# Opening the engines' region of a fused WKV and expert-FFN kernel without GpSimd's drain at its end

## The chip, the cores and the metric

The kernel runs on one core of a Trainium2 chip. The metric is device microseconds of one execution, and several executions are summed up by their median. Beside the time of an execution stands its span: the time from the first to the last instruction of the program that the profile of that execution recorded. The execution's time is a little longer than its span.

## The reference

There are 64 sequences of 64 tokens with 256 channels, in float32. The first layer normalises `x`, runs a decaying recurrence with the normalised `x` as keys and a second input as values, and adds the result to `x`. The second layer sends every token to its best one of 8 experts and adds what the expert gives, weighted. Cut to what matters:

```python
def step(carry, kv_t):                      # the recurrence, for each token of a sequence
    p, q, o = carry
    kt, vt = kv_t
    no = jnp.maximum(o, u + kt)
    A = jnp.exp(o - no); E = jnp.exp(u + kt - no)
    y = (A * p + E * vt) / (A * q + E)
    ...

x = x + wkv(w, u, layernorm(x), ctx)
h = layernorm(x).reshape(-1, 256)
top_vals, top_idx = jax.lax.top_k(h @ router_w.T, 2)
expert, weight = top_idx[:, 0], softmax(top_vals)[:, 0]
out = down_w[expert] @ (silu(gate_w[expert] @ h) * (up_w[expert] @ h))
x = x + weight * out
```

## The kernel before

The kernel has three stages. In the first, 4096 tokens go through the recurrence in 8 blocks of 512 tokens, pipelined over all five engines, and every block's rows are stored to a scratch array in DRAM. In the second, the tokens are sorted by expert into 39 tiles of 128 tokens. In the third, each tile is gathered from the scratch array, run through its expert's two matmuls, and scattered to the output `out`.

All of it stands in one function, `build`, and there is no scheduler: each engine's program is written out by hand in a function of its own, decorated with the engine (`@blk.sync`, `@blk.gpsimd`, `@blk.scalar`, `@blk.tensor`, `@blk.vector`), and the engines wait for one another on semaphores alone. The five functions belong to one region, the object `blk`, which line 313 opens and which closes at the end of the `with` block that begins in line 73. So the profile puts the instructions of the closing on line 73 (L73), and those of a like barrier at the program's opening on line 1120 (L1120), where the program is created.

```python
 73      with ctx:
...
313          blk = ctx.enter_context(nc.Block())
```

Only GpSimd (POOL in the profile) issues the gathers and scatters of the third stage. It runs its gathers 7 tiles ahead of its scatters, and its last instructions are scatters. Each scatter waits until the vector engine has made its tile `ob` (L1080), and adds 16 to one of four semaphores `put_out` when its data has landed:

```python
445              def scatter(n):
446                  wait(pool, ob_ready[n % 4], n // 4 + 1)
447                  pool.indirect_dma_start(
448                      out=out, out_offset=bass.IndirectOffsetOnAxis(ap=put_id[:, n:n + 1], axis=0),
...
450                      .then_inc(put_out[n % 4], 16)
```

SyncE (SP) issues the loads and stores of the first stage. Its last instructions wait for the landing of all 39 scatters. They go through the helper `wait`, so the profile shows them on its line, L86:

```python
363              for k in range(4):
364                  wait(sp, put_out[k], 16 * len(range(k, TILES, 4)))
```

After its function each engine branches to the closing of the region, which the framework makes. There, every engine has a DRAIN instruction, and a barrier joins the five: PE, DVE, ACT and SP each add one to a semaphore `gather` as part of their drain, GpSimd drains, waits until `gather` is 4, and adds to a semaphore `release`, for which the other four wait. With that the program ends.

Of the kernel before, what the change touches and what calls it, by code (L numbers as in the profile page):

```python
# [68 lines left out]
def build(nc, x, x_t, ctx_t, w, u, router, gate_up_t, down_t, consts, out):  # L69


    ctx = ExitStack()
    with ctx:  # L73
# [236 lines left out]

            return a.rearrange("p (s t) -> p s t", t=T)

        blk = ctx.enter_context(nc.Block())


        @blk.sync
# [809 lines left out]
```

## Time and profile before

| | us |
|---|---|
| median of 3 executions | 228.37 (227.07 to 229.68) |
| the profiled execution's own time | 227.52 |
| span of the profiled execution | 225.1 |
| time of the profiled execution outside its span | 2.4 |

Times in the profile count from the first instruction of the program. PE is the tensor engine's matmul part and PEld its loading of weights, DVE the vector engine, ACT the scalar engine, POOL GpSimd, SP SyncE. A name with a q behind it (POOLq, SPq) is the sequencer of that engine: the part that takes instructions in order and runs waits, branches, drains and semaphore instructions. These are not counted as busy time, so the views of busy time don't show them; the view of one source line does, with the start of the first and of the last instruction of each kind and its duration in nanoseconds.

### The profile page before, as it was taken

The numbers are of one execution on the slowest core, as the hardware profiler recorded it, in microseconds if no ns is written. First come the engines' busy times: TensorE is split into PE (matmuls) and PEld (weight loads), VectorE is DVE, ScalarE is ACT, GpSimd is POOL, SyncE is SP. The second block draws the span as 40 slices with busy tenths as digits, with TensorE's granted clock in tenths as the row PEclk, the third lists the DMA queues.
The fourth block names the chain that finished last, engine by engine and source line by source line (L and its number), as shares of the span: only waits on it lengthen the run. The fifth ranks groups of instructions, "written<-read, shape, count | busy, mean of one in ns | idle before, by whom it ended". The sixth has DMA issues, their size and how long they took to land.

```text
span 225.1 us, 3706 instructions
## 1 busy us (share of the span) xinstructions
PE 174.8 (78%) x824; PEld 124.8 (55%) x825; DVE 165.1 (73%) x511; ACT 103.1 (46%) x271; POOL 145.3 (65%) x144
## 2 busy tenths in 40 slices
PE   0349789689798988603189999999999999999930
PEld 0233475556667548402146777777777776776720
DVE  3897999999999798799436667666777676666620
ACT  2578679596967973238023323232323232232200
POOL 1294997978888672051471777777777777777550
PEclk9999999696978898555559999999999999999985
DMA  6688669497875854032041233333332333333200
GB/s 200 200 278 297 219 202 314 125 339 206 302 245 170 253 149 140 4 113 84 24 119 51 71 96 100 106 93 102 104 95 73 107 108 95 106 94 77 73 11 0
DMA packets 20727, 31.19 MB, mean 139 GB/s; under 512 B 2558, under 2 KB 14342, under 8 KB 20712
## 3 DMA queue, kind: packets, MB, share of 16 engines
q1 hardware_dynamic: 16520, 21.27, 29.1%
q0 software_dynamic: 3744, 9.51, 14.4%
q10 hardware_dynamic: 448, 0.23, 0.4%
q8 instruction: 6, 0.10, 0.2%
q14 instruction: 9, 0.07, 0.1%
HBM read 22.45 MB, written 9.47 MB: 142 GB/s over the span
## 4 chain that ended last, share of the span: by engine, by line
DVE 30%; PE 25%; issue 16%; POOL 15%; DMA 6%; ACT 4%; POOLq 1%; SPq 1%; DVEq 0%; ACTq 0%
POOL shared L441 10%; PE bank L770 8%; DVE sv L884 6%; POOL out L447 5%; DVE sk L884 5%; DMA shared<-x_rows,get_id 5%; DVE six L864 4%; PE bank L790 3%; PE bank L659 3%; DVE six L922 3%; PE bank L674 2%; DVE yt L894 2%; PE bank L684 2%; PE bank L746 2%; PE bank L696 2%
## 5 line engine op out<-in xcount | busy, mean ns | idle before, releaser
L770 PE MATMUL bank<-wgu,ngt 128*128 x156 | 54.9, 476 | 0.1
L447 POOL DMA_INDIRECT out<-ob,put_id x39 | 39.8, 1021 | 18.8 <-issue 11.6
L441 POOL DMA_INDIRECT shared<-x_rows,get_id x39 | 38.1, 978 | 19.3 <-issue 9.4
L790 PE MATMUL bank<-wdn,hht 88*128 x156 | 40.1, 380 | 0.0
L1051 DVE TENSOR_SCALAR ng<-shared 128x256 f32 (+1 forms) x39 | 18.9, 484 | 20.5 <-DMA shared<-x_rows,get_id 20.2
L618 ACT ACTIVATE ngt<-bank 128x256 f32<-128x256 f32 x39 | 15.0, 384 | 41.1 <-PE bank L746 41.0
L770 PEld LDWEIGHTS bank<-wgu,ngt 128*128 128x128 f32 x156 | 27.6, 196 | 9.9 <-issue 1.9
L696 PE MATMUL bank<-kc,shared 128*128 128x128 f32 x64 | 13.5, 379 | 20.3 <-ACT shared L548 20.3
L625 ACT ACTIVATE sg<-bank 128x176 f32<-128x176 f32 x39 | 12.4, 318 | 35.0 <-PE bank L770 35.0
L790 PEld LDWEIGHTS bank<-wdn,hht 88*128 88x128 f32 x156 | 26.5, 190 | 2.4 <-issue 0.2
L1062 DVE TENSOR_TENSOR hh<-bank,sg 128x176 f32<-128x176 f32 x39 | 13.1, 335 | 16.6 <-ACT sg L625 16.4
L376 POOL TENSOR_TENSOR ev<-shared 128x512 f32<-128x512 f32 x16 | 20.0, 1276 | 5.6 <-ACT shared L494 5.6
L696 PEld LDWEIGHTS bank<-kc,shared 128*128 128x128 f32 x64 | 10.6, 194 | 22.4 <-ACT shared L548 14.0
L388 POOL TENSOR_TENSOR x2t<-yt,shared 128x512 f32<-128x512 f32 x15 | 18.8, 1272 | 4.7 <-DVE yt L894 4.5
L746 PE MATMUL bank<-kc,ng 128*128 128x128 f32 x78 | 15.9, 286 | 6.3 <-DVE ng L1051 6.3
L684 PE MATMUL bank<-ev,diag 128*128 128x512 f32 x32 | 19.4, 692 | 1.0 <-DVE rwt L855 1.0
L398 POOL TENSOR_TENSOR eb<-eb,sk 128x504 f32<-128x504 f32 x16 | 19.8, 1262 | 0.0
L1080 DVE SCALAR_TENSOR_TENSOR ob<-bank,wt,shared 128x256 f32<-128x256 f32 x39 | 18.4, 473 | 1.1 <-PE bank L790 0.9
L884 DVE TENSOR_TENSOR_SCAN sv<-bank,ev 128x512 f32<-128x512 f32 x16 | 18.6, 1202 | 0.0
L884 DVE TENSOR_TENSOR_SCAN sk<-bank,shared 128x512 f32<-128x512 f32 x16 | 18.5, 1197 | 0.0
L659 PEld LDWEIGHTS bank<-rwt,x2t 128*128 128x128 f32 x128 | 16.6, 203 | 3.3 <-issue 3.3
L474 ACT ACTIVATE row<-bank 128x512 f32<-128x512 f32 x16 | 9.5, 595 | 17.8 <-PE bank L674 17.8
(102 smaller groups left out, 299.3 us busy)
## 6 DMA issues: line engine op xcount, KB each, us to landing
x_rows<-row SPq DMA_DIRECT2D x8, 532.0 KB, 3.9
shared<-ctx_t SPq DMA_DIRECT2D x8, 512.0 KB, 5.5
shared<-x_t SPq DMA_DIRECT2D x8, 512.0 KB, 4.6
shared<-x SPq DMA_DIRECT2D x7, 512.0 KB, 3.5
wgu<-gate_up_t SPq DMA_DIRECT2D x8, 352.0 KB, 6.0
wdn<-down_t SPq DMA_DIRECT2D x8, 176.0 KB
shared<-x_rows,get_id POOLq DMA_INDIRECT x39, 2.8
out<-ob,put_id POOLq DMA_INDIRECT x39, 2.5
```

The source lines that it names most:

```text
L376: nc.gpsimd.tensor_tensor(ev[h][:, g, :], ek[h][:, g, :], vt[h][:, g, :], ALU.mult).then_inc(ev_ready[h], 1)
L398: nc.gpsimd.tensor_tensor(now, now, by_seq(sk[h][:, g, :])[:, :, 0:T - 1], ALU.add)\
L441: pool.indirect_dma_start(out=xg[:, n, :], out_offset=None, in_=scratch, in_offset=bass.IndirectOffsetOnAxis(ap=get_id[:, n:n + 1], axis=0 ...
L447: pool.indirect_dma_start(out=out, out_offset=bass.IndirectOffsetOnAxis(ap=put_id[:, n:n + 1], axis=0), in_=ob[n % 4][:, :], in_offset=Non ...
L659: last = nc.tensor.matmul(logit_ps[:, j, :], x2t[h][:, g, j * P:(j + 1) * P], rwt[:, g, :], start=(g == 0), stop=(g == G - 1))
L684: nc.tensor.matmul(num_ps[g][:, :], diag[:, g, :], ev[h][:, g, :], start=True, stop=False)
L696: last = nc.tensor.transpose(kt_ps[g][:, j * P:(j + 1) * P], xn[h][:, j, g * P:(g + 1) * P], ident)
L746: last = nc.tensor.transpose(ngt_ps[k % 2][:, g * P:(g + 1) * P], ng[k][:, g * P:(g + 1) * P], ident)
L770: last = nc.tensor.matmul(gu_ps[k % 2][:, 0:2 * I], ngt[k][:, g, :], wgu_flat[:, g, bass.ds(at, 2 * I)], start=(g == 0), stop=(g == G - 1))
L790: last = nc.tensor.matmul(o_ps[k % 2][:, 0:C], hht[k][:, a, :], wdn_flat[:, a, bass.ds(at, C)], start=(a == 0), stop=(a == 1))
L884: vec.tensor_tensor_scan(state[h][:, g, :], decay_ps[g][:, :], data[h][:, g, :], 0.0, ALU.mult, ALU.add).then_inc(done[h], 1)
L1051: vec.tensor_scalar(ng[k][:, :], xt_[:, 0:C], xt_[:, MEAN:MEAN + 1], xt_[:, RSTD:RSTD + 1], ALU.subtract, ALU.mult).then_inc(ng_ready[k], 1)
```

## The change

The region is opened with an option that leaves out GpSimd's DRAIN at its closing.

```diff
-        blk = ctx.enter_context(nc.Block())
+        blk = ctx.enter_context(nc.Block(no_gpsimd_drain=True))
```

In the program as built, all five engines have the same instructions in the same order up to their branch to the closing. In the closing GpSimd's DRAIN is gone. PE, DVE, ACT and SP keep theirs, but these no longer touch a semaphore: a semaphore instruction behind each adds one to `gather` in its place, one instruction more for each of these engines. GpSimd's wait for `gather` to be 4, its `release`, and the waits for it are as before. The semaphores that SP waits for in line 364 are as before too.

## Rows read from the trace of the kernel before

**Rows 1.** Page, part 2: busy tenths of the span in 40 slices.
```profile
PE   0349789689798988603189999999999999999930
DVE  3897999999999798799436667666777676666620
ACT  2578679596967973238023323232323232232200
POOL 1294997978888672051471777777777777777550
```

**Rows 2.** Busy time of each engine between 219.5 and 225.1 us.
```profile
core 0: us, PE busy (x) PEld busy (x) DVE busy (x) ACT busy (x) POOL busy (x), PEclk, DMA share, GB/s
219.50:225.10 5.60, 0.00 (x0) 0.00 (x0) 0.00 (x0) 0.00 (x0) 0.00 (x0) 0.50 0.00 0
```

**Rows 3.** Timeline of the end: start, duration, engine, line, what [idle before].
```profile
214.83 0.98 POOL L447 DMA_INDIRECT out<-ob,put_id  x1 [1.29 <-DVE ob L1080]
...
215.71 0.48 DVE L1080 SCALAR_TENSOR_TENSOR ob<-bank,wt,shared 128x256 f32<-128x256 f32 x1 [0.38 <-PE bank L790]
216.13 0.98 POOL L447 DMA_INDIRECT out<-ob,put_id  x1 [0.32 <-issue]
217.41 0.99 POOL L447 DMA_INDIRECT out<-ob,put_id  x1 [0.30 <-issue]
```

**Rows 4.** Chain that ended last, its end: start, duration, what.
```profile
216.26 0.51 issue
216.76 1.64 POOLq L73
```

**Rows 5.** Line 73, the closing: count, ns min/median/max, first and last start.
```profile
L73 POOLq EVENT_SEMAPHORE  x2: 17/17/17, 224.9 to 225.0; - x2
L73 ACTq DRAIN  x1: 436/436/436, 212.5 to 212.5; - x1
L73 PEldq DRAIN  x1: 975/975/975, 214.7 to 214.7; - x1
L73 DVEq DRAIN  x1: 524/524/524, 215.7 to 215.7; - x1
L73 POOLq DRAIN  x1: 8090/8090/8090, 216.8 to 216.8; - x1
L73 SPq COMPARE_BRANCH  x1: 33/33/33, 219.7 to 219.7; - x1
L73 SPq DRAIN  x1: 7/7/7, 219.8 to 219.8; - x1
L73 SPq EVENT_SEMAPHORE  x1: 17/17/17, 225.0 to 225.0; - x1
...
L73 PEldq EVENT_SEMAPHORE  x1: 51/51/51, 225.0 to 225.0; - x1
```

**Rows 6.** Line 86 on SP: its waits, columns as in rows 5.
```profile
L86 SPq EVENT_SEMAPHORE  x16: 17/17/28, 15.4 to 219.6; - x16
```

**Rows 7.** Waits of SP: line, whom it waited for, us, times, longest.
```profile
SPq L73 <- PEq L73: 5.2, 1, 5.2
```

**Rows 8.** Instructions on `out`, the scatters.
```profile
L447 POOL DMA_INDIRECT out<-ob,put_id x39: 985/1019/1140, 124.4 to 217.4; - x39
...
DMA to landing us min/median/max: 2.1/2.5/3.2
```

**Rows 9.** Line 1120, the opening, columns as in rows 5.
```profile
L1120 POOLq DRAIN  x1: 176/176/176, 0.3 to 0.3; - x1
L1120 PEldq DRAIN  x1: 8/8/8, 0.4 to 0.4; - x1
```

## Prediction

> **What bounds the kernel now.** The change touches only the closing, so the question is what the last microseconds are made of. I began with the busy tenths in slices. A slice is 5.6 us, and in the last one every engine shows 0 [rows 1]. The stretch from 219.5 us to the end confirms it: 5.6 us in which no engine has a busy instruction and the DMA moves nothing [rows 2]. So the end of the span is set by something that the views of busy time don't count.
>
> The timeline shows the last work: the vector engine makes its last tile at 215.71, and GpSimd issues the last two scatters at 216.13 and 217.41, the last for 0.99 us, to 218.40 [rows 3]. The chain that ended last breaks off there too. Its last piece is POOLq on line 73, from 216.76, for 1.64 us, up to 218.40 [rows 4]. That is 6.7 us short of the span's 225.1, and a reader who stops at that view would not see what fills them.
>
> The rows of line 73 do [rows 5]. GpSimd's sequencer begins its DRAIN at 216.76 (216.8 in that row), while the last scatter is still ahead of it, and the DRAIN takes 8.09 us: it ends at 224.85. GpSimd's two semaphore instructions follow at 224.9 and 225.0, and the other engines' last ones at 225.0. So 0.24 us lie between the drain's end and the span's. Of the other drains the latest is SP's, at 219.8, 7 ns long; PE's ended at 215.7, DVE's at 216.2, ACT's at 212.9. SP came so late because its last wait, for the scatters' landings, ended at 219.6 [rows 6]. Then SP waited 5.2 us in the barrier [rows 7]. That row names PEq, but PE's drain had been done 4 us before SP's wait began. Where the engine named had long been done it was another, and the only one still at work is GpSimd with its DRAIN.
>
> So the span ends with two chains side by side: GpSimd's drain, to 224.85, and the landing of the last scatter with SP's wait for it, to 219.8. The first is 5 us later and sets the end.
>
> **The change part by part.** Removed: one DRAIN of 8.09 us. Of these, the first 1.64 us lie beside the last scatter's issue and the next 1.4 us beside its landing, to 219.8. Only the rest, 224.85 less 219.8, or 5.0 us, stands alone on the path. What is late next is SP's wait for the landings.
>
> Added: one semaphore instruction on each of four engines. On PE, DVE and ACT it runs more than 3 us before SP reaches its own, and costs nothing as long as SP is last. On SP it is on the path: 17 ns, as long as SP's other one [rows 5], and I allow 0.05 us with its issue. From there GpSimd's wait for four arrivals and the release run as before, 0.24 us. The new end is 219.8 + 0.05 + 0.24, about 220.1 us, and the gain 225.1 less 220.1, or 5.0 us.
>
> Nothing else moves. The order of all engines is the same up to the closing, so there is no reason for a change anywhere before 212 us.
>
> The cover that is lost: the landing of the last scatter was hidden behind the drain and now sets the end. In this execution SP's wait for it ended about 2.2 us after its issue began (217.41 to 219.6 [rows 3, 6]), near the shortest landing of the 39; the shortest is 2.1, the median 2.5 and the longest 3.2 [rows 8]. With the median the gain would be 0.3 us less, with the longest 1.0 us less, with the shortest 0.1 us more. So the gain lies between 4.0 and 5.1 us. I take 5.0, because the last scatter has no traffic behind it and in this trace its landing was a quick one.
>
> What the trace of before cannot show is what happens to GpSimd's pending business if nobody waits for it within the program. The nearest rows are both drains of GpSimd. At the opening, behind a few fills, the DRAIN takes 0.18 us [rows 9]; at the end, behind 78 gathers and scatters, it takes 8.09 us, of which 6.45 us come after the last scatter was issued at 218.40 and 5.0 us after all data had landed. So the long one is not waiting for data. If whatever ends an execution after the span has to do the same business, its price there lies between 0.18 and 8.09 us, and below zero is excluded, since there is nothing in the closing that the missing drain could make longer for another engine. I take zero inside the measured time, because the execution's own time is only 2.4 us longer than its span, which leaves little room for a further wait of GpSimd there; the other ends are the rivals below.
>
> The drains in this closing are 7, 436, 524, 975 and 8090 ns, so what a drain costs hangs on what its engine had before it [rows 5]. The Trainium skill, "VectorE: DVE Perf Modes", section "The DRAIN you can't avoid", speaks of drains of about 12 ns, constant, on all five engines, that belong to what the runtime puts ahead of a program and behind it. By that rule a removed drain would be worth 0.01 us, and a drain of the runtime behind the program would be met here as well. This trace contradicts the figure for the program's own drain. That such a drain follows the program is a thing that no row here shows, and it is the mechanism of the second and third case below.
>
> **How it stands to the median.** The profiled execution took 227.52 us, so the sum gives 222.5. The median of the runs is 228.37, 0.85 us above it, and the same gain from there gives 223.4. I forecast the middle, 223.0. Its own range, with the gain from 4.0 to 5.1 us and the start between the two times, and some 0.5 us for runs, is 221.7 to 224.9.
>
> **The rivals.**
>
> First, the wait goes on unseen: GpSimd finishes its business by itself from 218.40 on, and whatever ends the execution waits for GpSimd in any case. Then the span shrinks by 5.0 us, the time outside it grows by as much, and the measured time stays at 227.5 to 228.4. For it: the 5.0 us after the landings are GpSimd's own work, and the measured time does go on for 2.4 us past the span. Against it: nothing in the rows shows that anybody else ever waits for it.
>
> Second, the slower side: the business starts only when a drain asks for it, and a drain behind the program asks later than the old one did. The old one asked at 216.76 and could use the 3.1 us until SP arrived at 219.8 as cover; a new one would begin after the barrier at 220.1 and have none. With the 6.45 us that the drain took after the last issue it would end at 226.55, 1.45 us later than the old span, and the time would be 229.0 to 229.8; with the full 8.09 us it would end at 228.2, 3.1 us later, and the time would be 230.6 to 231.5. It turns the gain into a loss from a price of 5.0 us upward; below that it only eats part of the gain. Against it: the same as above, and in the whole kernel GpSimd issues a new gather or scatter about every 1.3 us, as its last two [rows 3], without such a cost showing in between.
>
> Third, a part of it: the business is wanted by somebody, but for 1 to 4 us only, since some of it was the drain's own. The time would then be 224.9 to 227.4. No row speaks for a particular size.
>
> That the option does nothing is excluded by the built program, in which the DRAIN is gone. That another engine's drain takes its place is excluded by rows 5: all four end by 219.85.
>
> **How the numbers follow.** I give the forecast 0.74, the unseen wait 0.12, the later drain 0.08 (half of it at 6.45 us, half at 8.09), and the partial case 0.06. A measurement of this kernel can tell a change of about 1% from none, which is 2.3 us here: under 226.1 is faster, over 230.7 slower. Faster is the forecast with two thirds of the partial case, 0.78. Slower is the later drain at its full price, 0.04. The rest, 0.18, is within 1%. The range that is to hold the time 8 times in 10 takes the forecast's own range, less its tails, the partial case, and the lower edge of the unseen wait: 221.7 to 227.6. The forecast's own range, 221.7 to 224.9, holds about 7 in 10.
>
> **What would show it right or wrong.** In the profile of the changed kernel line 73 should have no POOLq DRAIN; the last SP wait on line 86 should still end near 219.6, 2.1 to 3.2 us after the last scatter's issue; GpSimd's two semaphore instructions should stand some 0.1 to 0.3 us behind it, and SP's wait in the barrier should fall from 5.2 us to about 0.2; the span should be 220.1, up to 221.2 with a slow landing. Everything before 212 us should be as it was. The time outside the span tells the rivals apart: it stays at 2.4 us in the forecast, grows to about 7.4 in the first rival, and to 8.9 or more in the second. I would be wrong if the span stays near 225, or if it shrinks and the time does not.

## The result and the profile after

| us | before | after |
|---|---|---|
| median of the executions of this comparison | 227.87 (4) | 221.9 (4) |
| ratio, 95% interval | | 0.9723 (0.9649 to 0.9797) |
| the profiled execution's own time | 227.52 | 221.9 |
| its span | 225.1 | 219.8 |
| outside its span | 2.4 | 2.1 |

The kernel became faster, as forecast, and by somewhat more: 6.0 us between the medians of this comparison, where the working gave 5.0. The forecast was 223.0. The ratio puts the changed kernel at 221.6 us of 227.87, with 219.9 to 223.2 as its interval. So the forecast lies near the upper end of that interval, and the 221.6 lies just below 221.7, the lower end of both ranges that the prediction gave.

The closing in the profile of the changed kernel, the rows of line 73 (engine and operation, count, ns min/median/max, first and last start in us), answers to [rows 5]:

```profile
L73 ACTq EVENT_SEMAPHORE  x2: 17/17/17, 212.6 to 219.7; - x2
L73 PEldq EVENT_SEMAPHORE  x2: 51/51/51, 215.4 to 219.7; - x2
L73 DVEq EVENT_SEMAPHORE  x2: 21/21/21, 216.0 to 219.7; - x2
L73 SPq EVENT_SEMAPHORE  x2: 17/17/17, 219.6 to 219.7; - x2
L73 POOLq EVENT_SEMAPHORE  x2: 17/17/17, 219.6 to 219.7; - x2
L73 ACTq DRAIN  x1: 437/437/437, 212.1 to 212.1; - x1
L73 PEldq DRAIN  x1: 977/977/977, 214.4 to 214.4; - x1
L73 DVEq DRAIN  x1: 522/522/522, 215.4 to 215.4; - x1
L73 SPq COMPARE_BRANCH  x1: 33/33/33, 219.3 to 219.3; - x1
L73 SPq DRAIN  x1: 7/7/7, 219.5 to 219.5; - x1
```

GpSimd's DRAIN is not there. Its two semaphore instructions stand at 219.6 and 219.7, 0.1 us behind SP's drain, where before they stood 5.1 us behind it. Each of the other four engines now has two semaphore instructions, the added one first, and SP's added one, at 219.6, is the last arrival.

SP's last waits for the scatters, on its line 86, end here (compare [rows 6]):

```profile
L86 SPq EVENT_SEMAPHORE  x16: 17/17/28, 15.9 to 219.3; - x16
```

And SP's wait in the barrier (compare [rows 7]; the columns are us in total, times, longest):

```profile
SPq L73 <- PEq L73: 0.2, 1, 0.2
```

It fell from 5.2 to 0.2 us. The engine named is PEq again, which had been done for 4 us, as before.

The timeline of GpSimd's end (start, duration) answers to [rows 3]:

```profile
214.50 0.98 POOL L447 DMA_INDIRECT out<-ob,put_id  x1 [1.29 <-DVE ob L1080]
...
215.80 0.98 POOL L447 DMA_INDIRECT out<-ob,put_id  x1 [0.32 <-issue]
217.08 0.98 POOL L447 DMA_INDIRECT out<-ob,put_id  x1 [0.30 <-issue]
```

From the start of the last scatter to the end of the span it was 225.1 less 217.41, or 7.7 us, before; it is 219.8 less 217.08, or 2.7 us, now. The closing gave 5.0 us. The remaining 0.3 us of the span's 5.3 came from ahead of it: the last scatter was issued 0.33 us earlier.

The opening is as it was [rows 9]:

```profile
L1120 POOLq DRAIN  x1: 176/176/176, 0.3 to 0.3; - x1
```

If an execution without the drain left something to be done at the start of the next, this drain is one place where it could show. It does not show there.

### The profile page after: what moved, and what is told of

Read it like the earlier page. It is cut to its first block, busy times and chain, and to the rows that moved or that the text cites. A ratio compares the mean times of both kernels' runs of the same rounds, so it can differ in the third digit from the quotient of the medians.

```text
span 219.8 us, 3709 instructions
## 1 busy us (share of the span) xinstructions
PE 173.0 (79%) x824; PEld 121.9 (55%) x825; DVE 164.7 (75%) x511; ACT 103.4 (47%) x271; POOL 144.9 (66%) x144
## 4 chain that ended last, share of the span: by engine, by line
DVE 28%; PE 26%; issue 16%; POOL 15%; DMA 6%; ACT 6%; SPq 1%; DVEq 0%; ACTq 0%; POOLq 0%
POOL shared L441 9%; PE bank L770 8%; DVE sv L884 6%; POOL out L447 5%; DMA shared<-x_rows,get_id 5%; DVE sk L884 4%; PE bank L790 4%; DVE six L864 3%; DVE six L922 3%; PE bank L684 3%; PE bank L685 2%; PE bank L674 2%; DVE yt L894 2%; PE bank L696 2%; DMA shared<-x 2%
## 5 line engine op out<-in xcount | busy, mean ns | idle before, releaser
L770 PE MATMUL bank<-wgu,ngt 128*128 x156 | 54.1, 470 | 0.1
L1051 DVE TENSOR_SCALAR ng<-shared 128x256 f32 (+1 forms) x39 | 18.4, 471 | 20.3 <-DMA shared<-x_rows,get_id 19.6
L770 PEld LDWEIGHTS bank<-wgu,ngt 128*128 128x128 f32 x156 | 27.1, 193 | 9.5 <-issue 1.4
L696 PE MATMUL bank<-kc,shared 128*128 128x128 f32 x64 | 12.2, 352 | 21.8 <-ACT shared L548 21.8
L696 PEld LDWEIGHTS bank<-kc,shared 128*128 128x128 f32 x64 | 9.7, 182 | 23.6 <-ACT shared L548 14.6
L684 PE MATMUL bank<-ev,diag 128*128 128x512 f32 x32 | 20.4, 726 | 1.0 <-DVE rwt L855 1.0
L685 PE MATMUL bank<-sv,kc 128*128 128x504 f32 x32 | 18.2, 654 | 0.0
L659 PEld LDWEIGHTS bank<-rwt,x2t 128*128 128x128 f32 x128 | 15.7, 194 | 3.3 <-issue 3.3
```

The source lines that it names most:

```text
L684: nc.tensor.matmul(num_ps[g][:, :], diag[:, g, :], ev[h][:, g, :], start=True, stop=False)
L685: nc.tensor.matmul(by_seq(num_ps[g][:, :])[:, :, 1:T], ident, by_seq(sv[h][:, g, :])[:, :, 0:T - 1], start=False, stop=True).then_inc(num_ ...
L696: last = nc.tensor.transpose(kt_ps[g][:, j * P:(j + 1) * P], xn[h][:, j, g * P:(g + 1) * P], ident)
L770: last = nc.tensor.matmul(gu_ps[k % 2][:, 0:2 * I], ngt[k][:, g, :], wgu_flat[:, g, bass.ds(at, 2 * I)], start=(g == 0), stop=(g == G - 1))
L1051: vec.tensor_scalar(ng[k][:, :], xt_[:, 0:C], xt_[:, MEAN:MEAN + 1], xt_[:, RSTD:RSTD + 1], ALU.subtract, ALU.mult).then_inc(ng_ready[k], 1)
```

## The experiments

The theory was that the drain's own duration, as far as it stands alone on the path, is the whole price, that it does work of its own, and that nobody else has to do that work. Its rivals were the two of the prediction (the work goes on unseen and is waited for elsewhere; a later drain pays it), and that the form of the closing and not the drain sets the time.

**The drain put back by hand.** The region keeps the option; GpSimd's own function ends with a drain:

```diff
                 scatter(n)
+            pool.drain()
```

> The region keeps the option, and GpSimd gets a drain written by hand as its last instruction: the removed part put back alone, while the other four engines keep their added semaphore instruction. Theory (the drain's own duration is the whole price): a drain of 7.5 to 8.5 us on line 459, a span of 224.5 to 225.5 us, a ratio to the kernel before of 0.997 to 1.003, and a time outside the span of about 2.4 us if the drain has a hand in that. Rival (the price lies in the way the closing barrier is built): the time stays near 222 us, a ratio under 0.985.

Measured: 226.92 us in the median of 12 executions beside 227.61 for the kernel before, a ratio of 0.9979 (0.9952 to 1.0006). The rows of this drain and of the closing:

```profile
L459 POOLq DRAIN  x1: 8082/8082/8082, 217.0 to 217.0; - x1
...
L73 SPq DRAIN  x1: 7/7/7, 220.0 to 220.0; - x1
```

The drain takes 8.08 us, as before to 0.01, and the span is 225.3. So the time is the drain's, and the other change in the closing, the added semaphore instructions, costs nothing that can be seen behind a drain that ends 5 us after them. The time outside the span was 2.02 to 2.15 us, with the drain in place, not the 2.4 that were expected if the drain has a hand in it; it has none.

**A drain that starts after everything has landed.** GpSimd waits for its scatters first:

```diff
+            [wait(pool, put_out[k], 16 * len(range(k, TILES, 4))) for k in range(4)]
+            pool.drain()
```

> As drain_by_hand, but GpSimd first waits for the landing of all its scatters, so that nothing is under way when the drain begins at about 219.4 us. Theory (the drain does work of its own that nobody has done before, and starts it when it is asked): 5 to 6.5 us for the drain from there, an end of the span at 224.5 to 226.2 us. Rival A (the work goes on in the background from the last issue on, and the drain waits for its end): the drain ends where it did, at about 224.5 us, and so takes 5.0 us. Rival B (the drain waits for the transfers): under 0.5 us, a span of about 220 us.

```profile
L460 POOLq DRAIN  x1: 6443/6443/6443, 219.6 to 219.6; - x1
```

Measured: the drain took 6.44 us from 219.6 on, the span was 226.3, and the one execution took 228.41 us. In the kernel before, the drain ended 6.45 us after GpSimd had finished the issue of its last scatter (224.85 less 218.40 [rows 3, 5]). The two are equal to 0.01 us, although in the one case the scatters were still landing and in the other all had landed. So the drain doesn't wait for the transfers, and nothing goes on in the background: it does 6.4 us of work, and starts when it is asked and the engine is free. Both rivals in this expectation fall. The slower side of the prediction had this premise right: a drain that is asked for later costs the full price. From the start of the last scatter to the end of the span it is 9.0 us here (226.3 less 217.33), 1.3 us more than in the kernel before. The end of the span, expected at 226.2 at the latest, came 0.1 us later.

**Two drains in a row.**

```diff
+            pool.drain()
+            pool.drain()
```

> Two drains by hand, one after the other, at GpSimd's end. Theory (the drain works off what the gathers and scatters left): the first takes about 8 us, the second 0.2 us or less, like the one at the opening, and the span is that of drain_by_hand within 0.5 us. Rival (a fixed price of every drain once the queue has been used): the second takes 5 to 6.5 us, and the span is 229.5 to 231.5 us.

```profile
L459 POOLq DRAIN  x1: 8083/8083/8083, 215.4 to 215.4; - x1
```

```profile
L460 POOLq DRAIN  x1: 41/41/41, 223.5 to 223.5; - x1
```

Measured: the second takes 41 ns. What a drain costs depends on what is left to work off, and one drain clears it. The span was expected within 0.5 us of the one with a single drain by hand, and was 1.5 us shorter, 223.8: the last scatter was issued at 216.02, not at 217.61. How much executions differ there is taken up below.

**Drains between.** Five drains, with a known number of gathers and scatters between them:

```diff
+            pool.drain()
             LEAD = 7
-            for n in range(LEAD):
-                gather(n)
+            for n in range(LEAD): gather(n)
+            pool.drain()
...
-                scatter(n)
+                scatter(n); (n in (7, 23)) and pool.drain()
+            pool.drain()
```

> The changed kernel with five drains by hand on GpSimd: ahead of the first gather (none issued so far), behind the first 7 gathers, behind scatter 7 (16 more gathers and scatters), behind scatter 23 (32 more), and at the end (23 more). They stall the third stage, so the time is not the question, only what each drain takes beyond the end of the gather or scatter issued before it. Theory (the price goes by the number worked off, 6.44 us for 78, or 83 ns each): 0.2, 0.6, 1.3, 2.6 and 1.9 us. Rival A (a fixed price once the queue has been used): 0.2, and then 6.4 us each time. Rival B (a price paid once, such as fetching the routine that does it): one of the later four takes about 6 us and the others under 0.5. A drain that waits for the transfers would show 1 to 2 us each time.

Its drains, by their lines:

```profile
L451 POOLq DRAIN  x1: 46/46/46, 108.8 to 108.8; - x1
L454 POOLq DRAIN  x1: 4790/4790/4790, 115.7 to 115.7; - x1
L458 POOLq DRAIN  x2: 4023/4725/5427, 142.8 to 186.3; - x2
L459 POOLq DRAIN  x1: 3740/3740/3740, 225.4 to 225.4; - x1
```

The last issue ahead of each of the last four, from the timeline of GpSimd:

```profile
117.41 0.95 POOL L441 DMA_INDIRECT shared<-x_rows,get_id  x1 [0.30 <-issue]
...
143.57 1.12 POOL L447 DMA_INDIRECT out<-ob,put_id  x1 [0.30 <-issue]
...
187.88 1.02 POOL L447 DMA_INDIRECT out<-ob,put_id  x1 [0.30 <-issue]
...
226.00 0.98 POOL L447 DMA_INDIRECT out<-ob,put_id  x1 [0.30 <-issue]
```

A drain row says when the sequencer met it, which is ahead of the last issue (115.7 and 117.41 for the second drain); its end is start plus duration. To 0.01 us these four start at 115.67, 142.80, 186.26 and 225.35 in the trace. 115.67 + 4.79 is 120.46, and the issue ended at 118.36: 2.10 us beyond it, behind 7 gathers. In the same way 2.13 us behind 16, 2.79 behind 32, and 2.11 behind 23. The first drain, with no gather before it, took 46 ns. Neither theory nor rivals met all of this. The fixed price and the price paid once are out, since 32 cost more than 23 and 78 cost far more. Between 32 and 78 the price rises by 3.65 us for 46, or 0.08 each, close to the 0.083 of the theory, and 23 lies on that line (0.24 + 23 times 0.08 is 2.08). Behind 7 and 16 the line gives 0.8 and 1.5 us, and the drains do not fall below 2.1.

The landing of the last transfer is not what holds them up. The last gather or scatter ahead of the drains behind 7, 16 and 23 landed so long after its issue began:

```profile
DMA to landing us min/median/max: 2.7/2.7/2.7
DMA to landing us min/median/max: 2.6/2.6/2.6
DMA to landing us min/median/max: 2.1/2.1/2.1
```

That is 1.8, 1.4 and 1.1 us after the end of the issue, and the three drains ended 2.10, 2.13 and 2.11 us after it.

**A drain halfway.** To test the rule that came out of this:

```diff
-                scatter(n)
+                scatter(n); (n == 15) and pool.drain()
+            pool.drain()
```

> Two drains by hand: behind scatter 15, when 23 gathers and 16 scatters have been issued, and at the end, behind the other 39. The drains measured so far took, beyond the end of the last issue, 2.10 us behind 7, 2.13 behind 16, 2.11 behind 23, 2.79 behind 32 and 6.44 behind 78 gathers and scatters. Theory (a drain lasts until the last transfer has landed, or until it has worked off 0.24 us and 0.08 us for each gather and scatter, whichever is later): 3.3 us beyond the last issue for both drains, within 0.2. Rival (the price rises with the time or with the bytes of the whole program, not with the number since the last drain): the second is longer than the first, 4 us or more, or 6.4 again at the end.

```profile
L458 POOLq DRAIN  x1: 5912/5912/5912, 162.2 to 162.2; - x1
```

```profile
163.84 1.02 POOL L447 DMA_INDIRECT out<-ob,put_id  x1 [0.30 <-issue]
...
221.51 0.98 POOL L447 DMA_INDIRECT out<-ob,put_id  x1 [0.30 <-issue]
```

```profile
L459 POOLq DRAIN  x1: 4882/4882/4882, 220.9 to 220.9; - x1
```

Measured: 162.21 + 5.91 is 168.12, which is 3.27 us beyond the issue's end at 164.86; at the end, 220.86 + 4.88 is 225.74, 3.25 us beyond 222.49. Both are what was expected, and equal, so the price counts what was issued since the last drain. It does not count bytes: GpSimd's queue moved 5.09 MB up to the end of the first drain and 4.42 MB after it, in equally many packets (packets, MB, share of the engines):

```profile
q0 software_dynamic: 1872, 5.09, 27.3%
q0 software_dynamic: 1872, 4.42, 27.1%
```

The two halves together cost 6.5 us, as much as the one whole, and moving a part of the drain into the kernel saves nothing: from the first scatter to the last it takes 96.9 us (124.66 to 221.51) where the kernel before takes 93.0 (124.43 to 217.41), and the span is 226.0.

**The old closing with nothing left to drain.** The kernel before, without the option, with a drain by hand ahead of its closing:

```diff
         blk = ctx.enter_context(nc.Block())
...
                 scatter(n)
+            pool.drain()
```

> The kernel before, without the option, with a drain by hand as GpSimd's last instruction ahead of the closing, so that its own drain finds nothing left. It asks where the 0.3 us outside the span come from (2.39 us in the median of 17 executions of the kernel before, 2.1 us in every kernel with the option, with or without a drain by hand). If they come from the form of the closing (the other four engines' drains and semaphore instructions): 2.3 to 2.45 us outside the span, and a ratio of 0.998 to 1.002. If they come from a drain standing in the closing with work to do: 2.1 us, and a ratio of 0.996 to 0.999. On line 73 GpSimd's drain should take 40 to 180 ns.

```profile
L73 POOLq DRAIN  x1: 41/41/41, 224.3 to 224.3; - x1
```

Measured: 227.41 us in the median of 12 executions, ratio 0.9998 (0.9966 to 1.003), outside the span 2.22 to 2.43 us, median 2.37. The closing's own drain takes 41 ns and the time outside stays as long as in the kernel before. In the kernels with the option it is 2.0 to 2.2 us, with a drain or without. So 0.2 to 0.3 us outside the span come with the option and not with the drain's work. What in the closing's form makes them was not tried further.

**The size of the gain.** The changed kernel was measured again in three comparisons.

> The changed kernel once more, in five rounds. Theory: the gain is the stretch of GpSimd's drain that stood alone on the path, 5.0 us, and whatever is above that in the first comparison (6.0 us between the medians) is the spread of runs; then this comparison gives 4.6 to 5.6 us between the medians, a ratio of 0.976 to 0.980. Rival: the missing drain also shortens what follows the span (2.4 us outside the span before, 2.1 after); then the gain is 5.3 us or more and the time outside the span is 2.0 to 2.2 us in every run.

Measured: 221.37 us beside 227.61, ratio 0.9758 (0.9725 to 0.9791), a difference of 6.2 us between the medians, and 2.09 to 2.17 us outside the span. The theory's 4.6 to 5.6 is missed, and the rival's two numbers are met, though by the experiments above it is not the missing drain that shortens what follows the span.

> The changed kernel once more beside old_closing_drain_by_hand, on the same chip, for the size of the gain. The closing by the profiles is worth 5.0 us, and the time outside the span 0.3 us: together 5.3 us, a ratio of 0.9755 to 0.979. If it is again 5.9 us or more, over 0.5 us come from ahead of the closing and the missing drain has a further effect there.

Measured: 221.6 beside 227.41, ratio 0.9745 (0.9695 to 0.9796), 5.8 us. That is more than the 5.3 expected and less than the 5.9 that was to speak for a further effect; the interval takes in the expected ratios.

> The changed kernel again, for one question: whether anything is gained ahead of the closing. In the profiles the stretch from the last scatter's issue to the end is 7.67 us before and 2.71 us after, so 4.96 us are the closing's. The spans of 16 executions of the changed kernel have a mean of 219.56 us, those of 34 executions of the kernel before 225.05, a difference of 5.5 with a standard error of 0.24. Theory (nothing ahead of the closing, the rest is the spread of runs): the difference of these spans falls toward 5.0, under 5.4. Rival (a further gain of some 0.5 us ahead of the closing): it stays at 5.5 or above.

Measured: 222.15 beside 226.66, ratio 0.9791 (0.9745 to 0.9837), 4.5 us. With these, the mean span of 22 executions of the changed kernel is 219.66 us and that of 45 of the kernel before, all those of the later comparisons, 224.86: a difference of 5.20 with a standard error of 0.21. It fell toward 5.0, as the theory has it. A further gain ahead of the closing isn't needed to explain it; one of 0.2 or 0.3 us isn't excluded either. The profiles show none: the last scatter starts at 217.2 us in the mean of the four profiles of the changed kernel, and at 217.0 in the mean of the five of kernels that drain only at the end. From there to the end of the span it is 2.71 us in each of the four. The mean times differ by 5.43 us (227.17 and 221.74).

## Why the prediction was right, and where it was off

That the drain set the end, and how that was read, held: the views of busy time show nothing there, the chain breaks off at 218.40, and only the rows of line 73 name the drain. The wait that was put down to PEq was GpSimd's: it fell to 0.2 us when GpSimd's drain went, while PE's drain is as it was.

That 5.0 us of the 8.09 stood alone on the path was right to 0.04 us. From the last scatter's start to the end of the span it is 7.7 us before and 2.7 us after. What is late next is SP's wait for the landings, as said, and the landing was a quick one again, 2.2 us after its issue began (217.08 to 219.3). It was so in every profile: the last scatter landed 2.1 us after its issue began, the shortest time of the 39, so the slow landings in the prediction's range never came up at the end. The added semaphore instruction on SP costs the 0.05 us that were allowed for it.

The first rival, a wait that goes on unseen, would have lengthened the time outside the span to 7.4 us; it is 2.1. The second, a later drain at full price, had its premise right (the work starts only when asked, and costs 6.44 us then), but no such drain shows itself: the time outside the span is no longer, and the drain at the opening takes 176 ns in the changed kernel as before. The third would have left part of the gain. That the drain waits for no data was read rightly from the landings at 219.6. The Trainium skill's sentence, in "VectorE: DVE Perf Modes", section "The DRAIN you can't avoid", that drains of the runtime's own are about 12 ns and constant does not carry over to drains of a program: those in this closing run from 7 ns on SP to 8.09 us on GpSimd, and GpSimd's alone from 41 ns to 8.09 us, by what is left to work off.

The step that failed is the size of the gain and of its range, in "The change part by part" and "How it stands to the median"; the mechanism stands. There the time outside the span was taken as fixed, and a price below zero was called excluded. It is 2.08 us in the mean of 22 executions of the changed kernel, against 2.30 in 45 of the kernel before, and the old closing with nothing left to drain says that this comes with the option. The gain was then held between 4.0 and 5.1 us. The medians of the first comparison differ by 6.0, and the mean times over all executions by 5.43, which is 5.0 of the closing, 0.2 outside the span and 0.2 that lie within the spread of runs. And 0.5 us was allowed for runs, while the spans of single executions scatter by 0.8 us (standard deviation) in both kernels, so that a comparison of four with four can be off by more than that; what the 6.0 has above 5.43 lies within such spread.

The start was less of the miss: 227.87 in the first comparison lies between the 227.52 of one profiled execution and the 228.37 of a median of three. But over 45 executions the mean is 227.17, below both, and 223.0 stands 1.3 us above 221.74, the mean of the changed kernel.

Three numbers of the prediction do not follow from their own terms. The lower end of its range is 227.52 less 5.1 less 0.5, or 221.9, not 221.7. The partial case, 1 to 4 us of price, begins at 223.5, not 224.9. And from the landings at 219.6 to the drain's end are about 5.2 us, not 5.0. None of them touches the 5.0 us of the sum.

## What to carry to other kernels

An engine that has nothing left to compute can still set the end through its sequencer: when the last slice shows no busy engine, read the rows of the line that closes the program. A drain of GpSimd behind gathers and scatters that it issued itself cost here, beyond the end of the last issue, about 0.24 us and 0.08 us for each since the last drain, and never under 2.1 us where there was any; time that passed before it was asked for did not shorten it, and splitting it gained nothing. This program waits for the landing of all its output by semaphores anyway, on SP, so the drain at the end could be left out, and the gain was the drain's end less that wait's end, not the drain's duration. Whether that holds in a program without such a wait was not tried.

## What the runs showed of the hardware

The drain's price, beyond the end of the last issue, counts gathers and scatters issued since the last drain, not bytes and not data under way: 41 to 46 ns with none, 2.10 us behind 7, 2.13 behind 16, 2.11 behind 23, 2.79 behind 32, 3.25 and 3.27 behind 39, 6.45 behind 78, and 6.44 behind 78 with all of them landed. Each gather or scatter has 48 packets (1872 for 39), so the number of them and the number of packets are not told apart. What holds it at 2.1 us behind 7 and 16 is open; the landing of the last transfer came 0.3 to 0.7 us earlier.

Executions of one kernel differ by up to 3 us in span, and in these profiles about half as much arises at one place, the start of the third stage, where GpSimd waits for the first finished tile: between the three below the wait differs by up to 1.55 us. The first scatter, in the timeline of the kernel before, of the one with two drains, and of the one that drains after the landing (in brackets the idle time before it):

```profile
124.43 1.02 POOL L447 DMA_INDIRECT out<-ob,put_id  x1 [4.42 <-DVE ob L1080]
```

```profile
123.18 1.02 POOL L447 DMA_INDIRECT out<-ob,put_id  x1 [3.59 <-DVE ob L1080]
```

```profile
124.57 1.02 POOL L447 DMA_INDIRECT out<-ob,put_id  x1 [5.14 <-DVE ob L1080]
```

The same three kernels between 112 and 118 us and between 118 and 124 (busy time of PE, PEld, DVE, ACT and POOL, granted clock, share of the DMA, GB/s):

```profile
112.00:118.00 6.00, 4.38 (x11) 2.51 (x12) 1.79 (x6) 1.05 (x4) 4.55 (x5) 0.50 0.38 106
118.00:124.00 6.00, 6.00 (x27) 4.09 (x27) 3.77 (x15) 2.09 (x9) 1.14 (x2) 0.90 0.17 53
```

```profile
112.00:118.00 6.00, 4.76 (x13) 2.68 (x14) 2.14 (x9) 1.45 (x5) 4.61 (x5) 0.58 0.40 114
118.00:124.00 6.00, 6.00 (x32) 4.43 (x31) 4.24 (x18) 2.00 (x8) 1.77 (x2) 1.00 0.16 45
```

```profile
112.00:118.00 6.00, 4.94 (x12) 2.82 (x13) 2.19 (x9) 1.56 (x5) 4.40 (x5) 0.50 0.41 114
118.00:124.00 6.00, 6.00 (x24) 3.96 (x23) 3.26 (x13) 1.59 (x6) 0.94 (x1) 0.82 0.16 45
```

The wait is 4.42, 3.59 and 5.14 us where the granted clock between 118 and 124 us is 0.90, 1.00 and 0.82. PE is busy throughout that stretch in all three and gets through 27, 32 and 24 matmuls. Between 106 and 112 us PE was busy for 1.31, 0.96 and 0.96 us only, and the granted clock was 0.50, half of its full level. It rises to full at different moments: before 118 us in the kernel with two drains (0.58 ahead of it, 1.00 behind it), and at about 119 and 120 us in the other two, which is what the means 0.90 and 0.82 amount to. That is not the change's doing: the shortest wait and the longest are both in kernels that drain. That the clock causes the wait was not tried by itself.
